# Normalising on GpSimd and copying values on VectorE in a masked-attention kernel, with two small products moved in its tail

### What is the reference?

```python
qkv = layer_norm(x, g1, be1) @ w_qkv
scores = jnp.einsum('nhd,mhd->hnm', q, k) * SCALE
attn = softmax(jnp.where(adj != 0, scores, -inf), axis=-1)
x = x + jnp.einsum('hnm,mhd->nhd', attn, v).reshape(n, DIM) @ w_proj + b_proj
x = x + gelu(layer_norm(x, g2, be2) @ w1 + b1) @ w2 + b2
# second layer
h = x @ Wt.T + bt
s = leaky_relu(h @ Wa.T + ba, negative_slope=0.2)
w = softmax(where(adj > 0, s, NEG), axis=1)
y = x + (w @ h) @ Wp.T + bp
out = gamma * (y - mu) * rsqrt(var + EPS) + beta
```

### Which lines change?

1. For chunks 2 to 7 of x, GpSimd writes the normalised x (`(x - mean) * rstd`, two tiles behind each of the steps 3 and 5 of eight) in place of ScalarE; the product of mean and rstd falls away.
2. VectorE copies the values out of PSUM in place of ScalarE, ahead of its masks of the step behind the pair.
3. In the tail, the hidden rows of the last chunk but one come in the middle of the last `ff2`, and VectorE handles them ahead of the last `second_sum`.
4. `degrees` is cut in two halves, before and behind the last `turn_x2`. `column_sums` makes one column, not 128 equal ones, and ScalarE's copy spreads it.

```diff
-            nc.scalar.activation(csT[0:HID, :], ps[0:HID, B_OUT, 0:P], ACT.Copy).then_inc(cs_copied, 1)
+            nc.scalar.activation(csT[0:HID, :], ps[0:HID, B_OUT, 0:1].to_broadcast([HID, P]), ACT.Copy).then_inc(cs_copied, 1)
...
-                second_sum(i)
+                if i + 1 < NC:
+                    second_sum(i)
                 if i >= 1:
                     hidden(i - 1)
                     hidden_range(i - 1)
                     row_scores(i - 1)
+            second_sum(NC - 1)
...
-            def ff2(c):
+            def ff2(c, begin=0, end=SUB):
...
-                ff2(i)
                 if i + 1 < NC:
+                    ff2(i)
                     turn_h2(i + 1)
-                if i >= 1:
+                if 1 <= i < NC - 1:
                     hidden(i - 1)
+            ff2(NC - 1, 0, 2)
+            hidden(NC - 2)
+            ff2(NC - 1, 2, SUB)
...
-                    last = nc.tensor.matmul(ps[0:HID, B_OUT, 0:P], hsum[:, s, :], onesf,
+                    last = nc.tensor.matmul(ps[0:HID, B_OUT, 0:1], hsum[:, s, :], onesf[:, 0:1],
...
+            degrees(0, 2)
             turn_x2(NC - 1)
+            degrees(2, SUB)
             hidden(NC - 1)
             turn_range()
             spread_top()
             column_sums()
-            degrees()
...
+            def normalise(j, u):
+                pool.wait_ge(rstd_made, j + 1)
+                pool.wait_ge(xT_done, j - 1)
+                for s in range(2 * u, 2 * u + 2):
+                    last = nc.gpsimd.tensor_scalar(xn[:, j % 2, s, :], x_sb[:, j % 3, s, :], mv[:, j % 3, s, 0:1],
+                                                   rstd[:, j % 3, s:s + 1], ALU.subtract, ALU.mult)
+                if u == 1:
+                    last.then_inc(xn_made, 1)
...
+                if w + 2 < NC and o in (3, 5):
+                    normalise(w + 2, (o - 3) // 2)
...
-            def normalise(j):
-                act.wait_ge(offset_made, j - 1)
-                act.wait_ge(xT_done, j - 1)
-                for s in range(SUB):
-                    last = nc.scalar.activation(xn[:, j % 2, s, :], x_sb[:, j % 3, s, :], ACT.Identity,
-                                                bias=neg_mu[:, j % 3, s:s + 1], scale=rstd[:, j % 3, s:s + 1])
-                last.then_inc(xn_made, 1)
...
+            def values(j):
+                dve.wait_ge(v_done, j + 1)
+                nc.vector.tensor_copy(
+                    v_sb[:, j * SUB:(j + 1) * SUB, :].rearrange("p s (h k) -> p s h k", k=VW)[:, :, :, 0:HD],
+                    ps[:, pair_bank(PREP * j, 1), :].rearrange("p (s h k) -> p s h k", s=SUB, h=H))\
+                    .then_inc(v_made, 1)
...
             for k in range(TLS):
+                w, o = k // PREP, k % PREP
+                if k == 0 or 0 < w < NC and o == 1:
+                    values(w)
                 masks(k, 0)
```

More of the change, by code:

```diff
@@ L127, in gnn_kernel @@
         rstd = qb(3 * SUB).rearrange("p (u s) -> p u s", u=3)
-        neg_mu = qb(3 * SUB).rearrange("p (u s) -> p u s", u=3)
         sq_sum = q_words[:, 3 * CH:7 * CH].rearrange("p (i n) -> p i n", i=4)
@@ L147, in gnn_kernel @@
         eps_added = sem("eps_added")
-        rstd_made, offset_made = sem("rstd_made"), sem("offset_made")
+        rstd_made = sem("rstd_made")
         xn_made = sem("xn_made")
@@ L767, in ff2 @@
                     pe.wait_ge(x2_made, c)
-                for s in range(SUB):
+                for s in range(begin, end):
                     for m in range(NM):
@@ L772, in ff2 @@
                                                 start=m == 0, stop=m == NM - 1)
-                last.then_inc(ff2_done, 1)
+                if end == SUB:
+                    last.then_inc(ff2_done, 1)
             def hidden(c):
@@ L857, in project_columns, with degrees @@
                     .then_inc(csw_done, 1)
-            def degrees():
+            def degrees(begin, end):
                 pe.wait_ge(counts_in, 16)
                 pe.wait_ge(h2T_made, NC)
-                for s in range(SUB):
+                for s in range(begin, end):
                     last = nc.tensor.matmul(ps[:, B_TURN, s * NC * HG:(s + 1) * NC * HG],
@@ L865, in degrees @@
                                             identf[0:NC * HG, 0:NC * HG], start=True, stop=True)
-                last.then_inc(deg_done, 1)
+                if end == SUB:
+                    last.then_inc(deg_done, 1)
             def project_sums(j, parts=(0, 1)):
@@ L1314, in query_copy @@
                         .then_inc(q_copied, 1)
[L1316 to L1321, removed]
             def exp_direct(k):
@@ L1340, in _ @@
             norm_turned(1)
-            values(0)
             for k in range(TLS + 1):
@@ L1346, in _ @@
                         norm_turned(w + 1)
-                    values(w)
                 if w + 1 < NC and o == 4:
@@ L1351, in _ @@
                     query_copy(w + 1)
-                if w + 2 < NC and o == 7:
-                    normalise(w + 2)
                 if k < TLS:
@@ L1387, in statistics @@
                 dve.wait_ge(var_made, j + 1)
-                if j >= 2:
-                    nc.vector.tensor_scalar(neg_mu[:, j % 3, :], mv[:, j % 3, :, 0], -1.0, None, ALU.mult)
                 nc.vector.tensor_scalar(rstd[:, j % 3, :], mv[:, j % 3, :, 1], EPS, None, ALU.add)\
@@ L1477, in _ @@
             for k in range(TLS):
+                w, o = k // PREP, k % PREP
+                if k == 0 or 0 < w < NC and o == 1:
+                    values(w)
                 masks(k, 0)
-                w, o = k // PREP, k % PREP
                 if w + 2 < NC and o == 0:
```

### What did one profiled run look like?

One profiled execution on the slowest core, in us unless ns is written; L12 is line 12 of the kernel. 1 busy time (PEld: TensorE's weight loads), 2 busy tenths in 40 slices (PEclk: granted clock), 3 DMA queues, 4 the chain that ended last, 5 costly groups with the idle time before them and its releaser, 6 DMA issues.

```text
span 1200.3 us, 26984 instructions
## 1 busy us (share of the span) xinstructions
PE 1095.1 (91%) x9506; PEld 360.3 (30%) x9506; DVE 1075.1 (90%) x1549; ACT 1040.5 (87%) x1178; POOL 937.5 (78%) x1008
## 2 busy tenths in 40 slices
PE   5989899999999999999999989999999999899896
PEld 2233322222222222222222222222222222577554
DVE  6787789999999999999999999999999999575576
ACT  4999999999999999999999999999999999334200
POOL 5667679999999999999999879888988887453111
PEclk8999999999999999999999999999999999899798
DMA  5221215323432343234323323333333322646251
GB/s 160 89 71 54 88 50 143 90 85 89 116 93 78 93 121 91 69 102 120 92 64 121 107 71 92 93 104 92 94 91 106 90 65 63 152 115 263 80 166 39
DMA packets 45582, 118.94 MB, mean 99 GB/s; under 512 B 8609, under 2 KB 22754, under 8 KB 35202
## 3 DMA queue, kind: packets, MB, share of 16 engines
q1 hardware_dynamic: 32130, 98.39, 25.7%
q0 software_dynamic: 9216, 16.78, 7.5%
q10 hardware_dynamic: 4096, 1.97, 0.6%
HBM read 93.92 MB, written 23.20 MB: 98 GB/s over the span
## 4 chain that ended last, share of the span: by engine, by line
ACT 64%; PE 18%; issue 10%; DVE 5%; POOL 2%; DMA 0%; DVEq 0%; POOLq 0%; ACTq 0%
ACT probs L1333 34%; ACT probs L1327 27%; PE ps L827 4%; PE ps L1607 3%; DVE probs L1424 2%; PE ps L770 2%; PE ps L761 2%; PE ps L1524 1%; PE ps L1632 1%; ACT q_shift L1293 1%; PE ps L1519 1%; POOL probs L1222 1%; DVE acc_sb L1432 1%; PE ps L778 1%; PE ps L878 1%
## 5 line engine op out<-in xcount | busy, mean ns | idle before, releaser
L1424 DVE SCALAR_TENSOR_TENSOR probs<-m,ps 128x512 f32<-128x512 bf16 (+1 forms) x1024 | 924.0, 949 | 40.9 <-PE ps L1607 24.7
L1333 ACT ACTIVATE probs<-probs 128x1536 f32<-128x1536 f32 x512 | 857.8, 1681 | 0.3
L1222 POOL TENSOR_TENSOR probs<-probs,m 128x512 f32<-128x512 f32 x512 | 597.1, 1168 | 129.0 <-ACT probs L1327 109.1
L1632 PE MATMUL ps<-probs,v_sb 128*17 128x512 f32 x4096 | 537.0, 597 | 0.0
L1607 PE MATMUL ps<-kq 32*128 32x512 f32 x4096 | 379.0, 443 | 74.6 <-DVE probs L1424 13.2
L1327 ACT ACTIVATE probs<-ps 128x512 f32<-128x512 f32 x512 | 403.9, 789 | 8.2 <-PE ps L1607 6.6
L1607 PEld LDWEIGHTS ps<-kq 32*128 32x128 f32 x4096 | 157.6, 183 | 530.3 <-ACT probs L1327 459.5
L1209 POOL TENSOR_SCALAR m<-adj_in 128x512 bf16<-128x512 int32 x256 | 156.8, 613 | 0.0
L1632 PEld LDWEIGHTS ps<-probs,v_sb 128*17 128x17 f32 x4096 | 73.8, 95 | 170.6 <-issue 158.2
L414 POOL TENSOR_TENSOR v_sb<-v_sb,cols 128x4 f32<-128x4 f32 (+1 forms) x9 | 8.7, 969 | 66.2 <-DVE v_sb L688 66.2
L481 ACT ACTIVATE probs<-ps 128x256 f32<-128x256 f32 x16 | 5.4, 381 | 53.4 <-PE ps L827 46.1
(11 more groups left out here) (150 smaller groups left out, 550.4 us busy)
## 6 DMA issues: line engine op xcount, KB each, us to landing
adj_in<-in_adj_t SPq DMA_DIRECT2D x64, 1024.0 KB, 5.2
mask_t<-m POOLq DMA_DIRECT2D x64, 256.0 KB, 5.4
kq<-mask_t SPq DMA_DIRECT2D x12, 1024.0 KB, 5.6
attn_t<-acc_sb SPq DMA_DIRECT2D x16, 256.0 KB, 6.4
q_raw<-mask_t SPq DMA_DIRECT2D x4, 1024.0 KB, 22.1
q_shift<-in_x SPq DMA_DIRECT2D x8, 256.0 KB, 5.0
adj_in<-attn_t SPq DMA_DIRECT2D x16, 128.0 KB
adj_in<-inverse_t SPq DMA_DIRECT2D x8, 256.0 KB
```

The source lines that it names most:

```text
L1222: nc.gpsimd.tensor_tensor(pr, pr, m01[:, (k // 2) % MRING, :], ALU.mult).then_inc(postmasked, 1)
L1333: nc.scalar.activation(pr, pr, ACT.Exp, scale=UNIT).then_inc(exped, 1)
L1424: nc.vector.scalar_tensor_tensor(out=pr, in0=m.to_broadcast([P, n, CH]), scalar=1.0, in1=ps[:, b:b + n, :], op0=ALU.subtract, op1=ALU.add)\
L1632: last = nc.tensor.matmul(ps[RT * hh:RT * hh + VW, 6 + g, :], v_sb[:, t, h * VW:(h + 1) * VW], probs[:, k % SLOTS, hh // 2, (hh % 2) * CH: ...
```

### What were the times without the change?

| | before |
|---|---|
| median of 3 runs | 1199.23 us (1197.75 to 1199.83) |
| the profiled execution's own time | 1202.1 us |
| its span | 1200.3 us |
| busy over the span: PE / DVE / ACT / POOL | 1095.1 / 1075.1 / 1040.5 / 937.5 us |
| 25 to 165 us (140 us): PE / DVE / ACT / POOL busy | 127.41 / 110.81 / 133.13 / 92.86 us |
| 600 to 1000 us (400 us): PE / DVE / ACT / POOL busy | 372.08 / 390.73 / 398.19 / 341.34 us |
| 1104 to 1112 us: granted TensorE clock | 1.00 |
| 1116 to 1128 us: granted TensorE clock | 0.50 |
| 1132 to 1160 us: granted TensorE clock | 1.00 |

### What was expected?

ScalarE was taken to pace the first chunk's preparation (busy 133.1 of 140 us), the gain being TensorE's idle time. First chunk 7.5 us plus tail 1.5 us made 9 us: 1190 us, between 1185 and 1196.

### Faster or slower?

The kernel now needs 0.73% less time.

The changed kernel took 1189.95 us (median of 6 runs, 1188.71 to 1190.92) against 1198.52 us before (6 runs, 1197.75 to 1199.83). The ratio is 0.9927, 95% interval 0.9915 to 0.9939: 8.6 us less.

What follows compares the result with a forecast made beforehand.

Steps and rivals of the forecast that it cites:

- 7.5 us from the first chunk: First chunk's preparation: TensorE's gaps close for 7 to 9 us, VectorE's copies give back perhaps 1 us; about 7.5 us.
- 1.5 us from the tail: Tail: neighbour sums start about 1.7 us earlier; half is lost if the clock rises no earlier; 1.5 us counted.
- ScalarE's 14 us of relieved work: First chunk, 25 to 165 us: 24 normalising activations (9.8 us) and seven value copies (4.2 us) leave ScalarE; not the gain.
- TensorE's waits behind each burst of four normalisings: First chunk, before score products: 9.0 of 13.5 us idle on ScalarE's first exponential, gaps up to 1.5 us; closing brings 7 to 9 us.
- VectorE's price: First chunk: VectorE takes a copy of about 0.65 us per preparation ahead of queued masks, giving back perhaps 1 us in all.
- VectorE as the new pace: First chunk: eight copies of 0.65 us delay masks and bank releases, gaps move to VectorE, 1204 us; slower given 0.05.
- GpSimd absorbed the work: First chunk: GpSimd waited 46.5 us there and can absorb the normalising ahead of its use.
- The tail's two products: Tail chain: column sums (1.90 us) lose perhaps 0.3 us; degrees (1.84 us) fill two waits, each half overrunning some 0.2 us.
- the half that was forecast: Tail's first neighbour sums: they start at the half clock; if it rises no earlier, half of the 1.7 us is lost.
- The filled waits: Tail: degrees placed in TensorE's two waits around the last turning might keep the clock up, adding up to 3 us.

### Why was the prediction right, and which of its terms were off?

The forecast was 1190 us, 7.5 us from the first chunk and 1.5 us from the tail. The measured time is 1189.95 us. With the tail's edits alone the kernel was 2 us faster, which leaves about 6.5 us for the first chunk. That the total came out within 0.1 us is luck, since the two errors cancel.

**The main cause holds.** The prediction said that ScalarE's 14 us of relieved work isn't the gain, but TensorE's waits behind each burst of four normalisings are. The main cause of the measured outcome is that these waits close: from 25 to 165 us TensorE waited 9.0 us in six waits of 1.5 us on ScalarE's first exponential before, and not at all after. With the normalising alone moved to GpSimd the kernel took 1193.06 us against 1198.71 us. With the value copies alone moved, the waits stayed at 9.0 us and the kernel took 1200.70 us.

The burst is about half of it. Spreading the four normalisings over four steps, still on ScalarE, cut these waits to 3.1 us, and the kernel took 1194.23 us, 4.5 us less. Moving the normalising to GpSimd, with one GpSimd subtraction put out of VectorE's way, took 1190.80 us against 1199.4 us, 8.6 us less. The other half thus came only when the work left ScalarE, a part that the prediction did not tell apart from the burst.

**VectorE's price was set too low.** The prediction gave the copies "perhaps 1 us in all". With the copies alone moved, the kernel was 0.6 to 2.6 us slower, and TensorE's wait on VectorE's masks went from 3.7 to 6.1 us; in the changed kernel it is 6.5 us. This piece of its timeline shows one copy (start us, us):

```profile
82.42 0.69 DVE L1411 COPY v_sb<-ps 128x512 f32<-128x512 f32 x1
...
83.02 5.27 DVE L1424 SCALAR_TENSOR_TENSOR probs<-m,ps 128x512 f32<-128x512 bf16 x6
...
83.84 0.74 PE L1609 MATMUL ps<-kq 32*128 32x512 f32 x8 [0.59 <-DVE probs L1424]
```

The masks start when the copy ends, and TensorE waits 0.59 us for the first of them. The slower outcome that the prediction named, VectorE as the new pace, is real in kind, 0.4 us in each preparation of a chunk of x (19.9 us, against 19.45 us with the normalising moved and the copies left on ScalarE), but not in the size that 1204 us needs. TensorE's idle time before the score products fell by 13.5 - 6.6 = 6.9 us in all, close to the 6.5 us that the first chunk gained.

**GpSimd absorbed the work, but not for nothing.** As said, its wait before the masking fell from 47.4 to 25.1 us, and TensorE never waited for it directly. What the prediction left out is that GpSimd's work can hold up VectorE. With the normalising alone moved, an addition on VectorE took 2.40 us in place of 0.17 us beside a GpSimd subtraction, and that preparation took 23.0 us in place of 19.45 us. In the changed kernel the same addition took 0.69 us, and that preparation 20.4 us in place of 19.9 us.

**The tail's two products were sized wrong, the right way round.** The prediction let each half of the degrees overrun its wait by 0.2 us, and the column sums lose 0.3 us, so that the sums start 1.7 us earlier. Its 1.5 us doesn't follow from that: with half of 1.7 us lost to the clock, as it says, 0.85 us are left. The halves took 0.63 us each, at the full clock (both together had taken 1.84 us at the half clock), and ended before the wait did; the column sums went from 1.90 to 1.01 us. Against that came a wait it didn't name: the first neighbour sums stand 0.60 us for VectorE's low part of `h`. With the tail alone changed the kernel took 1196.66 us, 2 us less (1.1 to 3.1 us), against the 1.5 us forecast.

**The half clock took less than the half that was forecast.** The first 16 neighbour sums took 6.54 us in the changed kernel. They took 5.8 to 6.1 us in the profiled executions of five kernels that have the tail of before, and 5.71 us with the tail alone changed. So one of the two traces with the new tail shows a loss of 0.5 to 0.7 us, and the other none. The granted clock, after (stretch, its length, busy time of TensorE, its weight loads, VectorE, ScalarE and GpSimd, then the clock):

```profile
1106.00:1107.00 1.00, 0.97 (x8) 0.97 (x8) 0.00 (x0) 1.00 (x1) 0.61 (x1) 1.00 0.00 0
1107.00:1108.50 1.50, 0.13 (x2) 0.00 (x0) 1.26 (x5) 0.27 (x1) 0.68 (x1) 0.82 0.00 0
1108.50:1110.00 1.50, 0.58 (x2) 0.09 (x2) 1.26 (x9) 0.35 (x2) 0.00 (x0) 0.50 0.00 0
...
1116.00:1118.00 2.00, 2.00 (x6) 0.73 (x5) 0.61 (x3) 0.00 (x0) 0.00 (x0) 0.50 0.00 0
1118.00:1119.00 1.00, 1.00 (x5) 0.39 (x3) 0.00 (x0) 0.00 (x0) 0.00 (x0) 0.89 0.00 0
```

TensorE is at 1.2 GHz (0.50) from about 1108 to about 1118 us; it fell where TensorE was busy 0.13 of 1.5 us, waiting for VectorE's reductions. The filled waits didn't keep the clock up there: these 10 us at the half clock are as long as in four of the five with the tail of before. The stretch was about 13.5 us in the fifth, the kernel before itself, and about 7 us with the tail alone changed. What sets its length was not shown, so one trace can't size the tail's gain: against those four executions, the trace of the changed kernel gives 1.2 us and that of the tail alone 2.2 us.

### What carries over to other kernels?

What a busy engine costs is read at the engine that waits for it: here 14 us of work were taken off ScalarE, and 9.0 us of TensorE's waits closed, all of them on ScalarE's exponential behind the 9.8 us that had been done in bursts ahead of a needed result. Taking off the other 4.2 us, the value copies, closed none of them. Before moving a burst to another engine, try to spread it between the needed results (4.5 us here, with no work moved). Work moved to an engine whose results release the next step can cost time there even if the engine has idle time elsewhere: the value copies on VectorE, 0.69 us each, lost 0.6 to 2.6 us by themselves, and 0.4 us of each preparation inside the change. Beside the normalising they were no loss overall: five preparations of chunks of x in a row took 100.0 us with them and 100.8 us without, as VectorE's addition then took 0.69 us in place of 2.40 us beside GpSimd. Moving the GpSimd subtraction and leaving the copies on ScalarE brought more (97.3 us). That kernel with the tail's edits as well was not run.

### What did the runs show of the hardware that I had not expected?

A 128x4 addition on VectorE can take 2.40 us in place of 0.17 us when GpSimd is at work. In the run with the normalising alone moved, it began 0.01 us after a GpSimd subtraction of 1.26 us, and ended 0.04 us after the GpSimd masking that came right behind (118.92 + 2.40 = 121.32 us; 120.14 + 1.14 = 121.28 us); with what followed it cost that preparation 3.55 us (23.0 against 19.45 us). In the changed kernel, where the two meet at another moment, the same addition took 0.69 us once and ended 0.02 us after a GpSimd subtraction. Moving that subtraction by two steps took the 2.40 us away, and the first chunk went from 164.1 to 160.7 us.

The Trainium skill, on its page "SBUF — State Buffer", section "Who interferes with whom", says that a VectorE `tensor_scalar` can, in a mode that uses two ports, take a pair of SBUF ports that it shares with GpSimd, and that whoever issues first holds it for the whole instruction while the other is fully blocked. The traces agree as far as they go: the addition of 2.40 us above is a `tensor_scalar` and began 0.01 us after GpSimd's subtraction, and it stayed blocked over two GpSimd instructions in a row. That it ran in such a mode, and that it is these ports and no other lock, was not shown here.
